# Edge-feature scatters of a four-layer graph network: four in flight, sixteen blocks ahead of layer 1 and the others beside its pass

## The diff under test

- Scatters: four semaphores (`LIVE`) in turn; scatter n waits for scatter n - 4. Sixteen blocks (`EARLY`) are scattered at the start; then GpSimd waits for `tab_ready` at 4, which VectorE signals when layer 0's products are over, and scatters the other 33 blocks.
- The zero fill writes rows of 448 elements instead of 64.
- The one-hots of source and target of a chunk lie side by side: one compare, one load of slot rows and one `is_equal` each instead of two.
- The passes load block w before the store of block w - 2, which stands after the fifth chunk's load.
- `msg_made`, which nobody waited for, is gone.

```diff
 FT = WT // FCH
+LIVE = 4
+EARLY = 16
+PUTS = WT // LIVE
 CH = 7
...
 CHUNKS_R = -(-NB // RB)
+ZW = 448
+PAIR = 2 * CH
 EPS = 1e-5
...
         mark = sb("mark", [1, 8])
-        zero = sb("zero", [P, H + 1])
+        zero = sb("zero", [P, ZW])
 
...
         psplit0 = carve(0, NB * 3 * (D + 1), bf16)
-        ohs_c = [carve(19 + 1.75 * c, CH * P, bf16) for c in range(NC)]
-        oht_c = [carve(31.25 + 1.75 * c, CH * P, bf16) for c in range(NC)]
+        hot_c = [carve(19 + 3.5 * c, PAIR * P, bf16) for c in range(NC)]
+        ohs_c = [hot[:, 0:CH * P] for hot in hot_c]
+        oht_c = [hot[:, CH * P:PAIR * P] for hot in hot_c]
         ctw = [carve(43.5 + 12.25 * i, NB * P, bf16) for i in range(2)]
...
         qtab = carve(98, NB * H)
-        selS = [carve(73.5 + 1.75 * c, CH * P, bf16) for c in range(NC)]
-        selT = [carve(85.75 + 1.75 * c, CH * P, bf16) for c in range(NC)]
+        sel_c = [carve(73.5 + 3.5 * c, PAIR * P, bf16) for c in range(NC)]
+        selS = [sel[:, 0:CH * P] for sel in sel_c]
+        selT = [sel[:, CH * P:PAIR * P] for sel in sel_c]
         sumT = [carve(98 + 1.75 * c, CH * P, bf16) for c in range(NC)]
...
         fwin_in = [sem(f"fwin_in{i}") for i in range(2)]
-        feat_put = [sem(f"feat_put{i}") for i in range(2)]
+        feat_put = [sem(f"feat_put{i}") for i in range(LIVE)]
         placed_ready = sem("placed_ready")
...
             for i in range(NC):
-                z = feat_slot[i * (FROWS // NC):(i + 1) * (FROWS // NC), :].rearrange("(p r) f -> p r f", p=P)
-                sp.dma_start(z, zero[:, 0:D].rearrange("p (a f) -> p a f", a=1).to_broadcast((P, FROWS // NC // P, D)))\
+                rows = FROWS // NC * D // P // ZW
+                z = feat_slot[i * (FROWS // NC):(i + 1) * (FROWS // NC), :].rearrange("(p r a) f -> p r (a f)", p=P, r=rows)
+                sp.dma_start(z, zero[:, :].rearrange("p (a f) -> p a f", a=1).to_broadcast((P, rows, ZW)))\
                     .then_inc(filled[int(i > 0)], 16)
...
 
-                def load(w):
-                    if k == 4:
-                        for h in range(2):
-                            sp.wait_ge(feat_put[h], w * (FCH // 2 * FT * 16) + FCH // 2 * FT * 16)
+                def load(w, between=None):
                     for c in range(NC):
-                        if not isinstance(w, int):
+                        if not isinstance(w, int) or w > 0:
                             sp.wait_ge(pre_made, w * NC + (m * GB + c + 1 - NC))
-                        for kk, to in ((0, selS[c]), (1, selT[c])):
-                            row = slot_rows[bass.ds(w, 1), kk * NB + c * CH:kk * NB + (c + 1) * CH, :]
-                            sp.dma_start(to, row.rearrange("a k s -> a (k s)").to_broadcast((P, CH * P))).then_inc(slot_in[c], 16)
+                        rows = slot_rows[bass.ds(w, 1), c * PAIR:(c + 1) * PAIR, :]
+                        sp.dma_start(sel_c[c], rows.rearrange("a k s -> a (k s)").to_broadcast((P, PAIR * P))).then_inc(slot_in[c], 16)
                         if k == 4:
+                            if c == 0:
+                                for i in range(LIVE):
+                                    sp.wait_ge(feat_put[i], w * (PUTS * 16) + PUTS * 16)
                             fs = feat_slot.rearrange("(w p b) f -> w p (b f)", w=NB, p=P)
                             sp.dma_start(fslot[c], fs[bass.ds(w, 1), :, c * CH * D:(c + 1) * CH * D].rearrange("a p n -> p (a n)"))\
                                 .then_inc(slot_in[c], 16)
+                        if between is not None and c == 4:
+                            store(between)
 
                 def store(w):
                     sp.wait_ge(zb_kept, w + (m * NB + 1))
                     sp.dma_start(acc[k][bass.ds(w * P, P), :], ystage[:, 0:w_]).then_inc(y_stored, 16)
 
                 load(0)
-                with sp.Fori(1, NB) as w:
-                    load(w)
-                    store(w - 1)
+                load(1)
+                with sp.Fori(2, NB) as w:
+                    load(w, w - 2)
+                store(NB - 2)
                 store(NB - 1)
...
 
+            def puts_before(i, n):
+
+                return (n - i + LIVE - 1) // LIVE
+
             def fetch(w, c):
 
                 h = c % 2
                 first = pool.value_load(start_i[0:1, bass.ds(w, 1)], min_val=0, max_val=E - WE)
                 if not isinstance(w, int) or w > 0 or c >= 2:
-                    pool.wait_ge(feat_put[h], w * (FCH // 2 * FT * 16) + c // 2 * FT * 16)
+                    for i in range(LIVE):
+                        pool.wait_ge(feat_put[i], w * (PUTS * 16) + puts_before(i, (c - 1) * FT) * 16)
                 pool.dma_start(fwin[h].rearrange("p (t f) -> p t f", t=FT),
...
                 if not isinstance(w, int) or w >= 2:
-                    for h in range(2):
-                        pool.wait_ge(feat_put[h], w * (FCH // 2 * FT * 16) - FCH // 2 * FT * 16)
+                    for i in range(LIVE):
+                        pool.wait_ge(feat_put[i], w * (PUTS * 16) - PUTS * 16)
                 pool.dma_start(sidx_p[odd][:, :], sidx_w[:, bass.ds(w * WT, WT)]).then_inc(sidx_kept, 16)
...
                         n = c * FT + t
+                        i = n % LIVE
+                        if not isinstance(w, int) or w > 0 or n >= LIVE:
+                            pool.wait_ge(feat_put[i], w * (PUTS * 16) + n // LIVE * 16)
+                            pool.nop(nofuse=True)
                         pool.indirect_dma_start(
                             feat_slot, bass.IndirectOffsetOnAxis(ap=sidx_p[odd][:, n:n + 1].bitcast(u32), axis=0),
                             fwin[h][:, t * D:(t + 1) * D], None, bounds_check=FROWS - 1, oob_is_err=False)\
-                            .then_inc(feat_put[h], 16)
-                        if t == 2 and c < FCH - 1:
+                            .then_inc(feat_put[i], 16)
+                        if t == 4 and c < FCH - 1:
                             fetch(w, c + 1)
-                        if t == 2 and c == FCH - 1 and more:
+                        if t == 4 and c == FCH - 1 and more:
                             fetch(w + 1, 0)
-                        if t == 5 and c == FCH - 1 and more:
+                        if t == 6 and c == FCH - 1 and more:
                             fetch_rows(w + 1, 1 - odd)
...
             pool.wait_ge(filled[1], 16 * (NC - 1))
-            with pool.Fori(3, 5) as i:
+            with pool.Fori(3, EARLY // 2) as i:
                 put_features(i * 2, 0)
                 put_features(i * 2 + 1, 1)
-            pool.wait_ge(cs_made, NB * NC)
-            with pool.Fori(5, NB // 2) as i:
+            pool.wait_ge(flag_ready, 1)
+            fast = pool.value_load(flag_i[0:1, 0:1], min_val=0, max_val=1)
+            with pool.If(fast):
+                pool.wait_ge(tab_ready, 4)
+                pool.memset(mark[:, 7:8], 0.0)
+            with pool.Fori(EARLY // 2, NB // 2) as i:
                 put_features(i * 2, 0)
                 put_features(i * 2 + 1, 1)
             put_features(NB - 1, 0, False)
-            pool.wait_ge(flag_ready, 1)
-            fast = pool.value_load(flag_i[0:1, 0:1], min_val=0, max_val=1)
 
...
                     at = 2048 + (c + odd) % 2 * 512
-                    pe.wait_ge(slot_in[c], 48 * w + 48)
+                    pe.wait_ge(slot_in[c], 32 * w + 32)
                     if later(w, c, 2):
...
                         act.wait_ge(rows_made, w)
-                    o = PS[:, 3072:3072 + 2 * NB4].rearrange("p (k b) -> p k b", k=2)[:, :, 0:NB]
-                    nc.scalar.activation(sd1[:, 0:2 * NB].rearrange("p (k b) -> p k b", k=2), o, ACT.Copy)
-                    nc.scalar.activation(SD[:, bass.ds(w * (2 * NB), 2 * NB)].rearrange("p (k b) -> p k b", k=2), o, ACT.Copy)\
+                    o = PS[:, 3072:3072 + 2 * NB4].rearrange("p (k b) -> p k b", k=2)[:, :, 0:NB].rearrange("p k (c j) -> p k c j", c=NC)
+                    nc.scalar.activation(sd1[:, 0:2 * NB].rearrange("p (c k j) -> p k c j", c=NC, k=2), o, ACT.Copy)
+                    nc.scalar.activation(SD[:, bass.ds(w * (2 * NB), 2 * NB)].rearrange("p (c k j) -> p k c j", c=NC, k=2), o, ACT.Copy)\
                         .then_inc(sd_kept, 1)
...
                     if k == 4:
-                        nc.scalar.activation(hid[i], PS[:, at:at + CH * P], ACT.Relu).then_inc(msg_made, 1)
+                        nc.scalar.activation(hid[i], PS[:, at:at + CH * P], ACT.Relu)
                         nc.scalar.activation(parts3[i][:, 0:n], PS[:, at:at + CH * P], ACT.Relu).then_inc(pre_free, 1)
...
                         dve.wait_ge(sd4_made, w + 1)
-                    for k, to in ((0, ohs_c[c]), (1, oht_c[c])):
-                        at = (k * NB + c * CH) * 4
-                        last = V.tensor_tensor(
-                            to.rearrange("p (b s a) -> p b s a", b=CH, a=4),
```

(21 more changed lines are left out.)

## The program it belongs to

```python
x = layernorm(x + hypergraph_conv(x))          # layer 0: sums by source and by target, twice
e = relu(concat(edge_attr, x[dst], x[src]) @ We1 + be1) @ We2 + be2
agg = segment_sum(e, dst)                      # layer 1: the only one that reads edge_attr (206250 x 64)
x = layernorm(x + relu(concat(agg, x) @ Wn1 + bn1) @ Wn2 + bn2)
x = layernorm(x + segment_sum(sigmoid(k[dst] + q[src]) * v[src], dst) + x @ Ws + bs)   # layer 2
x = layernorm(x + lightgcn(x))                 # layer 3: a normalised sum over the edges
```

## The kernel as it stood

| what | value |
|---|---|
| time, median of 3 | 5509.07 us |
| span of the profiled execution | 7358.4 us |
| PE busy | 4866.3 us (66%) |
| DVE busy | 3454.7 us (47%) |
| ACT busy | 2501.9 us (34%) |
| POOL busy | 2368.3 us (32%) |
| scatters (line 753) | 1764, 1855.7 us, mean 1052 ns |
| mean granted TensorE clock | 0.811 |

### Its profile

The page is one execution under the profiler, slowest core; times in us unless marked ns, Lnnn a source line. Parts: engine busy times, 40 slices in busy tenths (PEclk is TensorE's granted clock), DMA queues, the critical chain, the costliest instruction groups (busy, mean ns, idle before and its releaser), DMA issues.

```text
span 7358.4 us, 157880 instructions
## 1 busy us (share of the span) xinstructions
PE 4866.3 (66%) x61948; PEld 4161.5 (57%) x61948; DVE 3454.7 (47%) x5668; ACT 2501.9 (34%) x3821; POOL 2368.3 (32%) x2387
## 2 busy tenths in 40 slices
PE   2773599623332223328959999999999758877857
PEld 2662488511220112117948888878878657777757
DVE  7992488200000000001046666666666468888842
ACT  1332499200000000000035555555555345555520
POOL 0787400577777777771000000000000013333310
PEclk9666799755555555558979999999999779999989
DMA  7963477722332222327933343443433144444457
GB/s 150 222 140 103 165 290 287 236 74 89 108 111 75 81 88 93 110 88 312 389 123 118 125 132 116 129 129 114 135 122 121 46 157 144 141 144 148 150 193 306
DMA packets 802722, 1103.68 MB, mean 150 GB/s; under 512 B 428155, under 2 KB 708081, under 8 KB 794988
## 3 DMA queue, kind: packets, MB, share of 16 engines
q1 hardware_dynamic: 721658, 986.29, 41.0%
q0 software_dynamic: 73696, 111.71, 5.3%
q10 hardware_dynamic: 7056, 0.91, 0.1%
HBM read 788.30 MB, written 314.35 MB: 150 GB/s over the span
## 4 chain that ended last, share of the span: by engine, by line
PE 35%; issue 26%; another core or an unknown queue 13%; DVE 9%; ACT 5%; DMA 5%; POOL 4%; SPq 2%; DVEq 0%; POOLq 0%; ACTq 0%
PE PS L1052 8%; POOL arena L685 4%; PE PS L1137 4%; PE PS L1141 4%; PE PS L1161 4%; PE PS L1089 4%; PE PS L1148 4%; DMA arena<-feat_slot 3%; PE PS L988 2%; PE PS L1120 2%; DVE arena L1726 1%; ACT arena L1343 1%; PE PS L827 1%; ACT arena L1347 1%
## 5 line engine op out<-in xcount | busy, mean ns | idle before, releaser
L753 POOL DMA_INDIRECT feat_slot<-SK,sidx_p x1764 | 1855.7, 1052 | 1060.5 <-issue 1039.8
L1137 PE MATMUL PS<-arena 128*128 128x128 bf16 x14406 | 1471.6, 222 | 271.6 <-DVE arena L1965 269.2
L1052 PE MATMUL PS<-arena 128*128 128x192 bf16 (+1 forms) x7203 | 832.8, 266 | 1028.1 <-issue 908.2
L1141 PE MATMUL PS<-arena 128*128 (+2 forms) x14406 | 1437.7, 209 | 1.9
L685 POOL TENSOR_TENSOR arena<-arena 128x448 bf16<-128x448 f32 x343 | 360.6, 1051 | 3349.2 <-ACT arena L1443 3349.2
L1052 PEld LDWEIGHTS PS<-arena 128*128 128x128 bf16 x7203 | 648.4, 103 | 1213.5 <-issue 1099.1
L1137 PEld LDWEIGHTS PS<-arena 128*128 128x128 bf16 x14406 | 976.9, 99 | 348.9 <-issue 170.6
L1141 PEld LDWEIGHTS PS<-arena 128*128 128x128 bf16 x14406 | 971.9, 100 | 4.3
L1985 DVE TENSOR_TENSOR arena<-arena 128x896 f32<-128x896 f32 (+1 forms) x686 | 588.3, 858 | 544.9 <-ACT arena L1435 540.1
L1443 ACT ACTIVATE arena<-arena 128x896 bf16<-128x896 f32 (+1 forms) x686 | 523.8, 764 | 634.4 <-DVE arena L1985 634.4
L1161 PE MATMUL PS<-arena 128*128 128x384 bf16 (+1 forms) x4802 | 705.8, 287 | 7.8 <-POOL arena L685 4.0
(11 more groups left out here) (238 smaller groups left out, 6438.0 us busy)
## 6 DMA issues: line engine op xcount, KB each, us to landing
arena<-slot_rows SPq DMA_DIRECT2D x1372, 224.0 KB, 4.5
arena<-cnt_t SPq DMA_DIRECT2D x147, 896.0 KB
arena<-cnt_t SPq DMA_DIRECT2D x147, 672.0 KB
feat_slot<-zero SPq DMA_DIRECT2D x7, 10976.0 KB, 54.0
cnt_t<-arena SPq DMA_DIRECT2D x49, 1568.0 KB
cnt_s<-arena SPq DMA_DIRECT2D x49, 1568.0 KB
arena<-feat_slot SPq DMA_DIRECT2D x343, 224.0 KB, 5.1
SK<-in_edge_attr_dram POOLq DMA_DIRECT2D x196, 288.0 KB
```

The source lines that it names most:

```text
L753: pool.indirect_dma_start(feat_slot, bass.IndirectOffsetOnAxis(ap=sidx_p[odd][:, n:n + 1].bitcast(u32), axis=0), fwin[h][:, t * D:(t + 1) ...
L1052: last = nc.tensor.matmul(PS[:, at:at + w3], ring[u % RING][:, of:of + P], esplit[:, (i * CH + w) * w3:(i * CH + w + 1) * w3], start=u == ...
L1137: last = nc.tensor.matmul(PS[:, to:to + P], selS[c][:, cut], qsplit[:, (b * 3 + s) * H:(b * 3 + s + 1) * H], start=s == 0 and (k != 4 or j ...
L1141: last = nc.tensor.matmul(PS[:, to:to + w_], selT[c][:, cut], dsplit[:, bass.ds(w * (3 * w_) + s * w_, w_)], start=False, stop=k != 4 and ...
```

## Measured

Change in run time: -0.41%.

The kernel after takes 5481.36 us (median of 20 runs, 5469.57 to 5489.81), the one before 5501.2 us in the same comparison (20 runs, 5475.67 to 5530.35): ratio 0.9959, 95% interval 0.9942 to 0.9976. It is 20 us faster, where 5310 us were forecast, 199 less than the 5509 that were known before.

What follows compares the result with a forecast made beforehand. Scatters were taken to slow layer 0's products, and PE to bound layer 1's pass except for stalls at block borders. Terms -130 - 196 + 100 + 40 - 10 = -196 us gave 5310 us, range 5120 to 5530.

Steps and rivals of the forecast that it cites:

- the smaller terms: Beside the counts, six more blocks of scatters cost some 40 us; merged one-hots and the wider fill gain 10 together.
- Layer 0 freed of scatters: Layer 0's products: taking all scatters out of this stretch, put at 640 to 1000 us, gains 130 us.
- Scatters beside the pass: Layer 1's pass: 33 blocks of scatters at 65 us each may bound it in part, returning perhaps 100 us.
- The load order: Layer 1's block borders: loads ahead of the store remove up to 4.0 us x 49 = 196 us.
- Six more blocks beside the counts: During the count stage: scattering six more blocks there costs some 40 us.
- The way to the other side: Layer 1's pass: four scatters in flight take over 2 us each, 2500 us set the pass; kernel 5700 us; slower overall 0.15.

## Looking back

### Why the prediction missed

The main cause: two effects of about the same size cancel. Loading a block ahead of the store of the block two before it shortens layer 1's pass (alone, it took the kernel before from 5509 to 5355 us, 153 us). Holding back the scatters of 33 blocks until layer 0's products are over makes them late for that pass, which then waits for them (without this one wait the kernel took 5325 us instead of 5481, 156 us). All the rest together, fill, merged one-hots and compares, sixteen early blocks and four scatters in flight, lies between 5355 and 5325 us: some 30 us. The three steps, -153 - 30 + 156 = -27 us, make a chain of measured kernels, so they add up by construction, to the 5509 us that the kernel before took beside them; against the 5501 us beside the kernel after it is -20. The 5481 us lie inside the stated range of 5120 to 5530, but by its width: three terms of the sum were off by 43, 77 and 110 us, all the same way, and the smaller terms together by some 60 the other way; a result within 1% had been given a chance of 0.11.

- **Layer 0 freed of scatters, forecast at -130 us: the step that failed first, and by most.** The profiled execution of before showed the products taking 2340 us with scatters beside them, and it was noted that its span is 1849 us longer than the timed run. The layer was then put at 640 to 1000 us in a timed run; the subtraction given for it (5509 - 3678 - 1200) yields 631, and no row gives the 1000. Measured, with scatters beside them and the schedule of the kernel before, the products take 675 us (1125 to 1800) and keep PE busy 94% of the time; with the scatters held back they take 650. Layer 1's pass starts at 1907 us with the scatters held back and at 1927 without that wait, so the gain was 20 us. Crawling products were a property of one execution, and a part of the crawl was still booked as a gain.
- **Scatters beside the pass, forecast at +100 us: mis-sized by a discount that nothing supported.** The rate was forecast well: 65 us per block, measured 62.3 (33 blocks from 1774 to 3829 us). So was the pace that the pass allows: 55 us, measured 57 (with the late scatters left out the last block starts 1749 us into the pass, and in the kernel after they begin 133 us ahead of it: 1882 / 33). By the prediction's own figures the scatters come 2145 - 33 x 55 = 330 us late, and it counted 100 "in part". Measured, with the late scatters left out against the kernel after: 177 us.
- **The load order, forecast at -196 us: right in kind, 28% too large.** A stall of 2 us at each block border and a slow start after it were to go. The wait for the feature load went (55.6 us in 800 before, none after), and a block takes about 37 instead of 40 us. But PE still idles 18.8 us in 800, about 0.87 us a block, and over 49 blocks (an estimate) that is as much as the 43 us between 196 and 153. The 35.8 us per block that the sum used leaves it out, and no run reached it: with no scatters at all beside it the pass took 1805 us, 36.8 a block. PE's loop in the program goes through two blocks at a turn, and the idle time comes at every second border; that the turn of the loop causes it was not tried.
- **Six more blocks beside the counts, forecast at +40 us: no net cost.** The last count matmul starts at 1103 us in the kernel after, where the one-hots are also merged, and at 1108 us in the kernel before with the new load order alone, which has the old ten blocks. A cost of the blocks that the merging hides is not excluded.
- **The way to the other side** was that four in flight would hold each scatter to over 2 us. That did not come: the late scatters of the kernel after follow each other at 1.73 us on average. (By its own 2500 us for them and the 1952 of the pass it would have been some 550 over today's and not 400.) In the pass 229 scatters run in 400 us with four in flight (1.75 us each) and 234 without a bound (1.71 us), in two kernels that differ in the merging too. 2% of the 2055 us of late scatters is some 45 us, and all waits for scatters that had not landed are 70 us there. So by this estimate four in flight makes up at most 70 of the 174 us by which the scatters are late, and the rest is the rate of the scatters themselves; no run lifted the bound in the kernel after. In the products the bound shows more (126 against 147 scatters in 220 us), but the kernel after scatters nothing there.

The lines of the last two comparisons, first of the kernel after without the wait for layer 0's products (four in flight), then of the kernel before with the new load order (no bound) (POOL busy us, x scatters, clock, DMA share, GB/s; layer 0's products, then the middle of the pass):

```profile
core 0: us, POOL busy (x), PEclk, DMA share, GB/s
1580.00:1800.00 220.00, 123.20 (x126) 1.00 0.96 390
2400.00:2800.00 400.00, 303.70 (x229) 1.00 0.56 171
```

```profile
1580.00:1800.00 220.00, 143.52 (x147) 0.99 1.00 406
2400.00:2800.00 400.00, 309.67 (x234) 0.99 0.58 170
```

How much of the remaining 30 us is fill, merging or the bound on scatters was not tried part by part.

### What to carry to other kernels

Background work that a later stage consumes in order has a deadline for each piece: here the last of 49 was needed 1749 us into layer 1's pass, and the scatters held back were done 33 x 62.3 - 133 = 1923 us into it, 174 us late, and the pass lost 180 (1985 us against 1805). Holding them back spared layer 0 just 20 us. As long as such a deadline is missed, a gain in the pass itself is partly hidden: the same load order was worth 153 us in the kernel before and 62 in the kernel after, where the scatters are late. Before a stretch of a profile is priced, its span is to be set against the timed run: where the two differ by a third, a busy share in that stretch is evidence of an order of events and not of a cost.

### What the runs showed of the hardware

A scatter of 128 rows of 256 bytes holds GpSimd for 0.97 us, or for up to 1.8 us beside layer 1's pass. The length goes by the VectorE instruction that runs when the scatter starts. The timeline of the kernel after, in the middle of the pass:

```profile
2505.52 0.99 POOL L771 DMA_INDIRECT feat_slot<-SK,sidx_p  x1 [0.30 <-issue]
...
2505.69 1.09 DVE L2003 TENSOR_TENSOR arena<-arena 128x896 f32<-128x896 f32 x1 [1.32 <-ACT arena L1455]
...
2512.92 1.09 DVE L2013 TENSOR_TENSOR arena<-arena 128x896 bf16<-128x896 f32 x1 [0.48 <-ACT arena L1463]
...
2513.05 1.81 POOL L771 DMA_INDIRECT feat_slot<-SK,sidx_p  x1 [0.30 <-DMA feat_slot<-SK,sidx_p]
...
2513.93 0.68 DVE L1970 TENSOR_SCALAR arena<-arena,pnum 128x1792 bf16<-128x1792 bf16 x1
...
2515.16 0.97 POOL L771 DMA_INDIRECT feat_slot<-SK,sidx_p  x1 [0.30 <-issue]
...
2515.93 1.09 DVE L2003 TENSOR_TENSOR arena<-arena 128x896 f32<-128x896 f32 x1 [1.31 <-ACT arena L1455]
...
2516.44 1.42 POOL L771 DMA_INDIRECT feat_slot<-SK,sidx_p  x1 [0.30 <-issue]
...
2516.94 0.62 DVE L1983 TENSOR_TENSOR arena<-sd,iota 128x896 bf16<-128x896 bf16 x1
```

The scatter at 2513.05 starts inside an f32 subtraction with two SBUF inputs (L2013, to 2514.01), takes 1.81 us and ends 0.85 us after it. The one at 2516.44 starts inside the subtraction of L2003 (to 2517.02), takes 1.42 and ends 0.84 us after it. The one at 2515.16 starts while VectorE runs nothing: 0.97. So does the one at 2505.52, and it takes 0.99 although a subtraction starts 0.17 us after it. Of the 229 scatters from 2400 to 2800 us, the 69 that start while VectorE runs nothing take 0.97 to 0.99 us, though in 51 of them a VectorE instruction starts before they end; the 71 that start inside L2013 end 0.83 to 0.87 us after it. It is read from the trace; no run took the VectorE instructions away. The Trainium skill, "SBUF — State Buffer", section "SBUF: two separate sides", says that VectorE and GpSimd share one pair of SBUF ports under an exclusive lock, which whichever starts first keeps for its whole instruction, and that a DMA issued by GpSimd waits while VectorE runs an instruction in a two-port mode, because its descriptors cannot be written. The order seen here (0.97 us for a scatter that starts first, an end 0.85 us behind VectorE's for one that starts second) agrees with such a lock.

This shows in the pace. Without a bound on the scatters in flight, a scatter takes 0.98 us and they follow each other at 1.50 us beside the products (147 in 220 us), where VectorE is 8% busy; beside the pass it takes 1.32 us and they follow at 1.71 us (234 in 400 us), where VectorE is 69% busy.

Contention for DMA hardly showed: with the products at a DMA share of 0.99, the scatters beside them cost 20 us in about 680.
